# First-norm statistics taken a step ahead of their use, with the position network and weight halves reordered, in a fused transformer block

## The chip, the cores and the metric

One core of a Trainium2 chip runs the whole program. The metric is device time in microseconds (us) of one execution: 535.01 us is the median of three runs of the kernel before (533.98 to 538.1). Engines are TensorE (PE), VectorE (DVE), ScalarE (ACT) and GpSimd (POOL); SyncE (SP) issues most DMAs.

## The reference, cut to what matters

Input x has 32 sequences of 64 tokens with 256 channels, all in float32. The block is

```
xn  = layernorm(x) * g_norm                          # the first norm
q   = l2norm(xn @ Wq) * q_scale                      # 16 heads of 64
k,v = xn @ Wkv                                       # one key and value head, plus a null key and value
sim = 8 * q k^T + bias(i - j), masked                # bias: a small network over the 127 offsets
z   = layernorm(softmax(sim) v @ Wout) * g_out
x   = x + decayed linear attention of z (Wq, Wk, Wv, Wo)
x   = x + ffn(mixture of 8 experts and a shared one of x)
```

The position network takes an offset through two hidden layers of 256 (linear, layer norm, silu) to 16 values, one for each head. Layer norm and softmax are the usual ones.

## The kernel before

Two sequences make a tile of 128 tokens, so there are 16 tiles. The five engines run their own instruction streams, in order, and wait on semaphores that count what the others have finished. Attention is a software pipeline: each engine calls `body(i)` for i from -2 to 18. In step i tile i+1 is normed and projected, tile i gets its scores and softmax, and tiles i-1 to i-3 pass through the value product, the output projection, the second norm and the linear attention. Steps up to 3 and from 14 on are written out, the ones between are a loop. Functions in tables such as `before_sums` or the last argument of `pipeline` are run at one named step only, at one named place of the body. The order of work was written by hand, and an instruction that waits holds all that stands behind it on its engine.

The matmuls that need precision are done in three passes over an upper and a lower half of each operand (`split_passes`, L330 to L332). ScalarE writes upper halves (`_h`), VectorE writes the lower ones (`_l`) as the difference.

In one step the order is this. ScalarE writes the normalised tile xn (L688), TensorE transposes it (L1380), and the scores of tile i follow (L1398). VectorE adds the masked bias (L1024) and takes maxima (L1027), GpSimd subtracts them (L589), ScalarE takes exponentials (L740), VectorE sums them (den, L1063) and inverts, and a step later GpSimd multiplies (pr, L575) and TensorE transposes pr (L1423). Beside it TensorE projects tile i+1 in three banks (L330 to L332), ScalarE squares them (L723), VectorE sums (L1035), GpSimd takes the power -1/2 (rn, L594), VectorE scales (qn, L1057), and TensorE transposes qn (L1369) at the start of the next step.

The first norm needs mean and variance of each row of x. VectorE's `row_stats(n)` takes them for a group of tiles (`X_GROUPS`, L265), and GpSimd's `norm_rows(n)` turns them into scale and shift (L505 to L510). The groups are 1, 1, 2, 4, 4 and 4 tiles. VectorE takes group n at the end of the body of step n-2; GpSimd handles group n right behind that body, ahead of the next step's pr:

```python
                if isinstance(i, int) and FIRST_I < i < FIRST_I + len(X_GROUPS):
                    row_stats(i - FIRST_I)
```

The bias: `bias_table` on VectorE (L922) writes the network's 16 x 127 values, SP stores them to device memory as a table with one row for each offset and reads them back in three DMAs as the bias of a tile (L367 to L372), behind them loads the last twelve tiles of x (L373), and GpSimd adds the key mask (`mask_bias`, L558). GpSimd's `row_constants` and `late_constants` write constants for later stages; the last of these sets free SP's loads of `late` and of the first weight unit.

Weights of the output projection (`wout_lower`, L952), the folded value and output weights of the linear attention (`fold_vo`, `wvo_upper`, `wvo_lower`) and the folded query and key weights (`fold_qk`) are made once, in steps -1 and 0. Behind the pipeline come the routing of tokens to experts, the experts and the dense layers, each started by what the one before it finished.

## Time and profile before

| | |
|---|---|
| median of three runs | 535.01 us (533.98 to 538.1) |
| the profiled execution | 535.28 us, of which the span of the trace is 533.5 us |
| mean granted TensorE clock | 0.939 of full speed |
| TensorE busy | 459.1 us (86%) |
| VectorE busy | 340.5 us (64%) |
| GpSimd busy | 276.3 us (52%) |
| ScalarE busy | 258.6 us (48%) |

A busy time is the time in which an engine had an instruction in work, a share is of the span. The granted clock is the TensorE clock that the throttle allowed, 1.00 being 2.4 GHz. The span is one execution; 1.8 us of the profiled execution's time lie around it.

### The profile page before, as it was taken

To read this page: it belongs to the slowest core of one execution; us is meant where nothing else is said; L and a number is where in the kernel's file an instruction comes from. 1 tells how busy PE (TensorE), PEld (TensorE's weight loads), DVE (VectorE), ACT (ScalarE), POOL (GpSimd) and SP (SyncE) were. 2 spreads that over 40 slices of the span, in tenths; PEclk is the share of its full clock that TensorE was granted. 3 is DMA by queue.
4 is the path that set the end of the run, shared out by engine and by line. 5 is a ranking of instruction groups with operands and counts; after the bars stand their busy time and mean duration, and the time that the engine had idled before them with its cause. 6 is when DMAs were issued, how large, how long until landed. Compare 5 with 4: busy or idle time off the path is not lost.

```text
span 533.5 us, 11720 instructions
## 1 busy us (share of the span) xinstructions
PE 459.1 (86%) x3977; PEld 403.8 (76%) x3977; DVE 340.5 (64%) x832; ACT 258.6 (48%) x512; POOL 276.3 (52%) x302
## 2 busy tenths in 40 slices
PE   4843867869999999999999896499989579999997
PEld 2642765768888888888888785498989359898986
DVE  4845667748888888888856475657664524444522
ACT  4413536446566656566652422346565234453442
POOL 3566756858797988889750777400000523425100
PEclk9956879979999999999998998979999879999999
DMA  7560100640909191001010232265763212213011
GB/s 251 127 165 0 31 1 2 218 147 6 340 22 322 42 303 61 29 0 31 1 31 2 89 109 99 86 203 178 216 185 114 87 33 60 79 41 94 26 41 39
DMA packets 51647, 52.16 MB, mean 98 GB/s; under 512 B 6677, under 2 KB 49047, under 8 KB 51609
## 3 DMA queue, kind: packets, MB, share of 16 engines
q1 hardware_dynamic: 47988, 42.98, 25.5%
q0 software_dynamic: 3072, 8.39, 4.9%
q8 instruction: 23, 0.38, 0.3%
q10 hardware_dynamic: 548, 0.28, 0.2%
q14 instruction: 16, 0.12, 0.1%
HBM read 22.03 MB, written 29.62 MB: 97 GB/s over the span
## 4 chain that ended last, share of the span: by engine, by line
PE 45%; POOL 19%; issue 14%; DVE 12%; ACT 5%; DMA 3%; SPq 2%; POOLq 0%; DVEq 0%; ACTq 0%
PE bank L330 7%; PE bank L331 6%; PE bank L332 6%; POOL slot_x L603 6%; PE bank L335 4%; PE bank L336 4%; PE bank L1686 3%; DVE den L1063 2%; POOL sim L589 2%; POOL pr L575 2%; POOL rn L594 2%; DVE qn L1057 2%; ACT oT_h L736 2%; PE bank L1423 2%; PE bank L1398 2%
## 5 line engine op out<-in xcount | busy, mean ns | idle before, releaser
L612 POOL DMA_INDIRECT yg<-slot_y,yrow x32 | 34.2, 1067 | 121.0 <-DMA slot_y<-yb 76.6
L594 POOL TENSOR_TENSOR rn<-sc,half 128x6 f32<-128x6 f32 (+1 forms) x48 | 60.2, 1275 | 11.3 <-DVE sc L1038 10.3
L1279 DVE TENSOR_TENSOR hl<-hw,hh 128x512 fp32r<-128x512 f32 x32 | 22.2, 693 | 57.1 <-ACT hw L860 57.1
L858 ACT ACTIVATE hh<-bank,late 128x512 fp32r<-128x512 f32 x32 | 22.0, 688 | 53.5 <-PE bank L1686 42.0
L330 PE MATMUL bank<-wqkv_h,xnT_h 128*128 128x384 f32 x96 | 38.2, 398 | 7.0 <-DVE sim L1024 4.2
L589 POOL TENSOR_TENSOR sim<-sim,mx 128x1040 f32<-128x1040 f32 x16 | 30.9, 1933 | 17.6 <-DVE mx L1027 17.6
L575 POOL TENSOR_TENSOR pr<-pe,rden 128x1024 f32<-128x1024 f32 x16 | 30.4, 1903 | 14.9 <-DVE rden L1066 14.2
L603 POOL DMA_INDIRECT slot_x<-xs,posi x32 | 31.4, 981 | 11.2 <-issue 9.4
L335 PE MATMUL bank<-wout_h,oT_h 128*128 128x256 f32 x128 | 33.4, 298 | 3.7 <-DVE oT_l L1049 3.3
L1035 DVE TENSOR_REDUCE ss<-sq 128x6 f32<-128x384 f32 (+1 forms) x48 | 25.3, 528 | 16.4 <-ACT sq L723 16.1
L558 POOL TENSOR_TENSOR biasm<-bias,mneg 128x1040 f32<-128x1040 f32 x16 | 35.7, 2230 | 0.1
L331 PE MATMUL bank<-wqkv_l,xnT_h 128*128 128x384 f32 x96 | 35.1, 365 | 0.0
L332 PE MATMUL bank<-wqkv_h,xnT_l 128*128 128x384 f32 x96 | 34.6, 360 | 0.0
L335 PE MATMUL bank<-w_h,hh 128*128 128x256 f32 x128 | 32.6, 287 | 0.0
L723 ACT ACTIVATE sq<-bank 128x384 f32<-128x384 f32 (+1 forms) x48 | 22.7, 478 | 20.0 <-PE bank L332 19.9
L702 ACT ACTIVATE zn<-bank,nb,rs 128x256 f32<-128x256 f32 x16 | 9.0, 565 | 47.8 <-POOL nb L584 47.8
L336 PE MATMUL bank<-w_l,hh 128*128 128x256 f32 x128 | 32.0, 283 | 0.0
L336 PE MATMUL bank<-wout_l,oT_h 128*128 128x256 f32 x128 | 32.0, 287 | 0.0
L1049 DVE SCALAR_TENSOR_TENSOR oT_l<-bank,colsc,oT_h 128x512 fp32r<-128x512 f32 x32 | 22.6, 746 | 13.7 <-ACT oT_h L736 13.7
L1024 DVE TENSOR_TENSOR sim<-bank,biasm 128x65 f32<-128x65 f32 (+1 forms) x64 | 24.1, 422 | 9.7 <-PE bank L1398 5.6
L335 PEld LDWEIGHTS bank<-wout_h,oT_h 128*128 128x128 f32 x128 | 24.7, 193 | 6.2 <-issue 2.6
L330 PE MATMUL bank<-wu_h,bxT_h 128*128 x80 | 24.9, 312 | 2.5 <-DVE bxT_l L1228 2.5
(310 smaller groups left out, 1539.2 us busy)
## 6 DMA issues: line engine op xcount, KB each, us to landing
slot_x<-zrow SPq DMA_DIRECT2D x4, 4352.0 KB, 14.4
xq<-slot_x SPq DMA_DIRECT2D x40, 128.0 KB, 2.0
slot_y<-yb SPq DMA_DIRECT2D x20, 256.0 KB, 2.3
fstage<-in_f_W SPq DMA_DIRECT2D x4, 512.0 KB, 4.8
out<-p_all SPq DMA_DIRECT2D x8, 256.0 KB, 2.1
xs<-in_x SPq DMA_DIRECT2D x1, 1536.0 KB, 7.8
raw_out<-in_c_Wout SPq DMA_DIRECT2D x1, 1024.0 KB, 9.0
stage<-in_m_wgate SPq DMA_DIRECT2D x8, 128.0 KB, 2.1
```

Of the source, the lines that this page charges most:

```text
L330: e.matmul(dst, stat[0], mov[0], start=start, stop=False, **kw)
L331: e.matmul(dst, stat[0], mov[1], start=False, stop=False, **kw)
L332: return e.matmul(dst, stat[1], mov[0], start=False, stop=stop, **kw)
L335: e.matmul(dst, stationary, moving[0], start=start, stop=False, **kw)
L336: e.matmul(dst, stationary, moving[1], start=False, stop=False, **kw)
L558: e.tensor_tensor(biasm[:, :, :], bias[:, :, :], (mneg[:, i:i + 1, :] if isinstance(i, int) else mneg[:, bass.ds(i, 1), :]).to_broadcast([ ...
L575: e.tensor_tensor(pr[:, :].rearrange('p (h k) -> p h k', h=H), pe[:, :, 0:S], rden[:, :].rearrange('p (h o) -> p h o', o=1).to_broadcast([ ...
L589: e.tensor_tensor(sim[:, :, :], sim[:, :, :], mx[:, :].rearrange('p (h o) -> p h o', o=1).to_broadcast([P, H, NK]), ALU.subtract).then_inc ...
L594: e.tensor_tensor(rn[:, lo:hi], sc[:, lo:hi], half[:, lo:hi], ALU.pow).then_inc(sems['rn'], 1)
L603: e.indirect_dma_start(out=xdram.ap()[:, :], out_offset=bass.IndirectOffsetOnAxis(ap=posi[:, t, r:r + 1], axis=0), in_=xs[:, t, :], in_off ...
L612: e.indirect_dma_start(out=yg[:, g % 2, r, t, :], out_offset=None, in_=ydram.ap()[:, :], in_offset=bass.IndirectOffsetOnAxis(ap=yrow[:, g ...
L1035: e.reduce_sum(ss[:, lo:hi], sq[:, lo:hi, :], AX_X).then_inc(sems['ss'], 1)
```

## The change

`X_GROUPS` becomes 2, 2, 4, 4, 4 tiles. VectorE takes group 1 in step -1 behind the values, and groups 2, 3 and 4 in steps 0, 1 and 2 ahead of qn (`before_norms`). GpSimd handles group 1 behind the first mask add, together with the late constants, and groups 2, 3 and 4 in steps 1, 2 and 3 ahead of the subtraction of the maxima (`before_exponents`). The position network's second norm is taken ahead of the first tile's split, its transposes ahead of the first bank of the first projection, its output layer ahead of the second bank, and the bias table ahead of the first sums. ScalarE's first weight half moves ahead of the first tile's copy, its second silu ahead of the last weight half, and its exponential table load between the first two squares. The lower half of the output weights is made in two parts, one in step -1 and one in step 0. The key fold moves behind the values, the two one-column products of the value fold to the start, its upper half to step 1 and its lower half to step 2. TensorE gets a wait for that last half after step 2.

```diff
-        X_GROUPS = ((0, 1), (1, 2), (2, 4), (4, 8), (8, 12), (12, NT))
+        X_GROUPS = ((0, 2), (2, 4), (4, 8), (8, 12), (12, NT))
...
-                norm_rows(1)
                 e.tensor_copy(bias[:, :, S:NK], nullb.rearrange('p (h o) -> p h o', o=1)).then_inc(sems['pc'], 1)
                 e.wait_ge(sems['pc'], upto('pc'))
                 row_constants()
-                late_constants()
 
             def first_bias():
                 e.wait_ge(sems['ld_bias'], 16 * 3)
                 mask_bias(0)
+                norm_rows(1)
+                late_constants()
             after_keys = {0: first_bias}
 
+            before_exponents = {1: lambda: norm_rows(2), 2: lambda: norm_rows(3), 3: lambda: norm_rows(4)}
+
             def after_first_scores():
-                norm_rows(2)
                 e.wait_ge(sems['t_fold'], 3)
                 e.wait_ge(sems['a_wouth'], 1)
                 e.wait_ge(sems['t_mlp'], 3)
                 e.wait_ge(sems['v_rawqkv'], due(NB3))
 
             def mask_decay():
-                norm_rows(4)
                 e.wait_ge(sems['a_decay'], 3)
                 e.affine_select(out=decay[:, :], in_=decay[:, :], compare_op=ALU.is_gt, fill=0.0, base=0, pattern=[[-1, P]], channel_multiplier=1).then_inc(sems['pc'], 1)
...
-                norm_rows(3)
-                e.wait_ge(sems['v_lower'], 1)
+                e.wait_ge(sems['v_lower'], 2)
 
             def mask_bias(i):
                 e.wait_ge(sems['sim'], due(NS4 * i))
...
+                at_step(before_exponents, i)
...
-            pipeline(e, body, {-2: after_norm0, -1: after_first_projection, 0: after_first_scores, 1: after_second_scores, 2: mask_decay, 3: lambda: norm_rows(5)})
+            pipeline(e, body, {-2: after_norm0, -1: after_first_projection, 0: after_first_scores, 1: after_second_scores, 2: mask_decay})
             e.wait_ge(sems['st_zero'], 16 * ZPARTS)
             for b, (t0, n) in enumerate(BATCHES):
...
-            def before_first_squares():
+            def after_first_xn():
                 e.wait_ge(sems['ld_qkv'], 16 * 2)
                 qkv_upper(2)
+            after_xn = {-1: after_first_xn}
+
+            def before_first_squares():
                 e.wait_ge(sems['ld_q2'], 16 * 1)
                 qkv_upper(1)
+                silu(1)
                 qkv_upper(0)
-                silu(1)
+
+            def after_first_square():
+                e.activation(warm[:, 1:2], half[:, 0:1], ACT.Exp).then_inc(sems['a_warm'], 1)
+            after_keys_square = {-1: after_first_square}
 
             def wout_upper():
                 e.wait_ge(sems['ld_out'], 16 * 1)
...
-            before_squares = {-1: before_first_squares, 0: wvo_upper, NT: lambda: x_upper(1)}
-
-            def warm_exp():
-                e.activation(warm[:, 1:2], half[:, 0:1], ACT.Exp).then_inc(sems['a_warm'], 1)
+            before_squares = {-1: before_first_squares, 1: wvo_upper, NT: lambda: x_upper(1)}
 
             def decay_exp():
                 e.wait_ge(sems['v_decay'], 1)
...
+                at_step(after_xn, i)
...
+                        if m == 0:
+                            at_step(after_keys_square, i)
...
-            pipeline(e, body, {-1: lambda: [wout_upper(), warm_exp()], 0: decay_exp, 1: decay_log, 2: lambda: [decay_power(), wt_upper()], NT - 1: first_x, NT: lambda: router_exp(0), NT + 1: lambda: x_upper(2)})
+            pipeline(e, body, {-1: wout_upper, 0: decay_exp, 1: decay_log, 2: lambda: [decay_power(), wt_upper()], NT - 1: first_x, NT: lambda: router_exp(0), NT + 1: lambda: x_upper(2)})
             e.wait_ge(sems['x1'], due(NT))
...
+                for k in range(KD):
+                    e.tensor_tensor(col(GOS + k), col(GO + k), col(OSC), ALU.mult).then_inc(sems['vc'], 1)
+                    e.wait_ge(sems['vc'], upto('vc'))
+                position_stats(1)
+                lower_qkv(2)
+                position_scale(1)
             after_xn = {-1: after_first_xn}
 
             def before_first_sums():
-                lower_qkv(2)
-                position_stats(1)
                 lower_qkv(1)
-                position_scale(1)
                 lower_qkv(0)
+                bias_table()
 
             def bias_table():
...
-            before_second_sums = {-1: bias_table}
+            before_second_sums = {}
 
             def fold_qk():
                 e.wait_ge(sems['t_fold'], 1)
                 e.tensor_copy(woT[:, :, :], bank[6][:, :].rearrange('p (k n) -> p k n', k=KD)).then_inc(sems['v_fold'], 1)
                 e.wait_ge(sems['v_fold'], upto('v_fold'))
+
+            def fold_keys():
                 e.wait_ge(sems['t_fold'], 2)
                 for k in range(KD):
                     e.scalar_tensor_tensor(mqk[:, k, :], bank[7][:, k * D:(k + 1) * D], col(GO + k), goutr[:, :], ALU.mult, ALU.mult).then_inc(sems['v_fold'], 1)
...
-            def wout_lower():
+            def wout_lower(n):
                 e.wait_ge(sems['a_wouth'], 1)
-                e.tensor_tensor(wout_l[:, :, :], raw_out[:, :, :], wout_h[:, :, :].bitcast(F32), ALU.subtract).then_inc(sems['v_lower'], 1)
+                part = slice(n * HP // 2, (n + 1) * HP // 2)
+                e.tensor_tensor(wout_l[:, part, :], raw_out[:, part, :], wout_h[:, part, :].bitcast(F32), ALU.subtract).then_inc(sems['v_lower'], 1)
                 e.wait_ge(sems['v_lower'], upto('v_lower'))
 
             def decay_sum():
...
             def fold_vo():
-                for k in range(KD):
-                    e.tensor_tensor(col(GOS + k), col(GO + k), col(OSC), ALU.mult).then_inc(sems['vc'], 1)
-                    e.wait_ge(sems['vc'], upto('vc'))
                 e.wait_ge(sems['t_fold'], 3)
                 e.tensor_scalar(wvo_f[:, 0, :], bank[6][:, 0:D], col(GOS), None, ALU.mult).then_inc(sems['vc'], 1)
...
-            before_sums = {-1: before_first_sums, 0: lambda: [fold_vo(), wvo_lower()], 1: decay_sum, 2: decay_rate, 3: wt_lower, NT: lambda: x_lower(1), NT + 1: lambda: router_places(0)}
+            before_sums = {-1: before_first_sums, 0: fold_vo, 1: decay_sum, 2: lambda: [wvo_lower(), decay_rate()], 3: wt_lower, NT: lambda: x_lower(1), NT + 1: lambda: router_places(0)}
             before_lower = {LAST_I: lambda: x_lower(2)}
-            before_norms = {-1: fold_qk}
+            before_norms = {-1: fold_qk, 0: lambda: row_stats(2), 1: lambda: row_stats(3), 2: lambda: row_stats(4)}
+            after_v = {-1: lambda: [wout_lower(0), row_stats(1), fold_keys()], 0: lambda: wout_lower(1)}
 
             def row_stats(n):
                 t0, t1 = X_GROUPS[n]
-                e.wait_ge(sems[('ld_x0', 'ld_x0', 'ld_x1', 'ld_x2', 'ld_x2', 'ld_x2')[n]], 16 * 1)
+                e.wait_ge(sems[('ld_x0', 'ld_x1', 'ld_x2', 'ld_x2', 'ld_x2')[n]], 16 * 1)
                 for t in range(t0, t1):
                     last = e.bn_stats(stx[:, t - t0, :], xs[:, t, :])
                 last.then_inc(sems['mvx'], 1)
...
-                if isinstance(i, int) and FIRST_I < i < FIRST_I + len(X_GROUPS):
-                    row_stats(i - FIRST_I)
+                at_step(after_v, i)
 
             def split_dense(c):
...
-            pipeline(e, body, {-2: after_first_stats, -1: lambda: wout_lower(), NT - 1: lambda: x_lower(0), NT: after_values})
+            pipeline(e, body, {-2: after_first_stats, NT - 1: lambda: x_lower(0), NT: after_values})
             e.wait_ge(sems['x1'], due(NT))
...
+                if m == 0:
+                    hidden_transpose(1)
                 if m == 1:
-                    hidden_transpose(1)
-                if m == 2:
                     hidden_project(1)
                 e.wait_ge(sems['v_rawqkv'], due(m + 1))
...
+
+            def after_third_scores():
+                e.wait_ge(sems['v_lower'], 3)
 
```

In TensorE's stream `after_third_scores`, which waits for `v_lower` 3, is run after step 2, and a later wait for `v_lower` 3 becomes 4.

## Rows read from the trace of the kernel before

**Rows 1.** Stretches: from:to and length, busy us (instructions) by engine, PEclk, DMA share, GB/s.
```profile
24.00:128.00 104.00, 70.61 (x698) 61.20 (x701) 67.00 (x176) 45.78 (x92) 69.50 (x87) 0.80 0.26 76
128.00:270.00 142.00, 141.42 (x1690) 126.06 (x1694) 121.83 (x288) 89.74 (x188) 121.92 (x112) 1.00 0.33 109
```

**Rows 2.** TensorE in order of time, scores of steps 0 to 6: start, us, engine, line, tile.
```profile
30.46 2.01 PE L1398 MATMUL bank<-kh,qT 64*64 64x65 f32 x64 [0.31 <-ACT qT L694]
...
54.15 2.01 PE L1398 MATMUL bank<-kh,qT 64*64 64x65 f32 x64 [0.31 <-ACT qT L694]
...
68.49 1.16 PE L1398 MATMUL bank<-kh,qT 64*64 64x65 f32 x64
...
89.37 1.16 PE L1398 MATMUL bank<-kh,qT 64*64 64x65 f32 x64
...
112.42 2.01 PE L1398 MATMUL bank<-kh,qT 64*64 64x65 f32 x64
...
127.90 1.16 PE L1398 MATMUL bank<-kh,qT 64*64 64x65 f32 x64
...
141.80 1.16 PE L1398 MATMUL bank<-kh,qT 64*64 64x65 f32 x64
```

**Rows 3.** The chain of waits in step 0: start, us, engine, tile, line.
```profile
25.18 2.23 POOL nmx L505
...
32.67 0.13 POOL iota_e L499
32.88 2.21 POOL biasm L558
...
37.92 1.94 DVE colsc L966
```

**Rows 4.** All engines in order of time, from step 0 to step 1.
```profile
49.58 0.75 DVE L991 BATCH_NORM_STATS2 stx<-xs 128x6 f32<-128x256 f32 x2
...
52.18 0.60 ACT L688 ACTIVATE xn<-xs,nbx,rsx 128x256 f32<-128x256 f32 x1 [5.58 <-issue]
```

**Rows 5.** The chain of waits at steps 2 and 4.
```profile
68.07 1.41 DVE stx L991 x4
69.61 0.29 DVE mvx L996 x3
...
71.75 1.91 POOL pr L575
...
107.82 0.20 POOL nmx L505
...
109.34 0.21 POOL nbx L510
```

**Rows 6.** Waits from 24 to 128 us: who for whom, us in total, times, longest.
```profile
POOL nmx L505 <- DVE mvx L996: 14.7, 5, 3.9
```

**Rows 7.** All engines in order of time, single instructions of the start.
```profile
17.88 0.27 DVE L922 TENSOR_SCALAR relT<-bank,colsc 16x64 f32<-16x64 f32 x1 [1.12 <-PE bank L1309]
...
21.69 1.28 ACT L662 ACT_TABLE_LOAD   x1
...
24.22 1.35 SPq L372 DMA_DIRECT2D bias<-rel_scratch  x2
...
25.07 2.29 DVE L952 TENSOR_TENSOR wout_l<-raw_out,wout_h 128x2048 fp32r<-128x2048 f32 x1
```

**Rows 8.** DMA issues up to 60 us: tile, queue, KB each, us to landing.
```profile
xs<-in_x SPq DMA_DIRECT2D x1, 1536.0 KB, 7.8
...
rel_scratch<-relT SPq DMA_DIRECT2D x1, 256.0 KB, 5.4
...
bias<-rel_scratch SPq DMA_DIRECT2D x2, 128.0 KB, 4.1
```

**Rows 9.** The chain of waits in a projection of step 1: two neighbouring passes.
```profile
58.38 0.32 PE bank L331
58.70 0.18 PE bank L332
```

More of the change, by code:

```diff
@@ L1539, in first_x @@
                 e.wait_ge(sems['ld_late'], 16 * 2)
-                e.wait_ge(sems['v_lower'], 3)
+                e.wait_ge(sems['v_lower'], 4)
                 for t in range(NT):
@@ L1553, in _ @@
             before_values = {NT - 1: first_x, NT: lambda: logits(0)}
-            pipeline(e, body, {-1: after_first_projection, 0: after_first_scores, 1: after_second_scores, NT: lambda: logits(1)})
+            pipeline(e, body, {-1: after_first_projection, 0: after_first_scores, 1: after_second_scores, 2: after_third_scores, NT: lambda: logits(1)})
             e.wait_ge(sems['x1'], due(NT))
```

## The prediction, made before the change was run

> **What bounds the kernel now.** I read the stretches first. From 128 to 270 us TensorE is busy 141.42 of 142 us at a granted clock of 1.00; from 24 to 128 us it is busy 70.61 of 104 us at 0.80 [rows 1]. So the steady loop is full, and the filling of the loop is not. Next I read where the score matmuls (L1398) of each step start. Steps 5 to 6 are 13.90 us apart; steps 0 to 5 are 23.69, 14.34, 20.88, 23.05 and 15.48 us apart [rows 2]. Above five steps of 13.90 that is 27.9 us of excess. Everything behind step 5 follows from it in order, so what is saved ahead of step 5 should arrive at the end.
>
> The chain of waits tells where the excess lies. Before step 0's scores can be used, GpSimd works off the norm of tile 1 (held 2.23 us at its first instruction) and all constants, until 32.80, and only then adds the mask to the bias at 32.88 [rows 3]. After the maxima, VectorE folds the value-output product: its two one-column products wait 1.94 us from 37.92, the fold, its copy on ScalarE and its lower half follow, and only then the sums and reciprocal norms (rn) that the next tile needs [rows 3]. At the end of step 0 the statistics of tiles 2 and 3 start at 49.58, the normalised tile only at 52.18, and the scores of step 1 can't start before 54.15 [rows 2, 4]. At later steps the same pattern holds back pr: statistics from 68.07 to 69.90, then GpSimd's norm, then pr at 71.75 [rows 5]. At step 4 the norm takes 107.82 to 109.55 [rows 5]. GpSimd has stood idle for those statistics for 14.7 us in five waits, with pr queued behind each of the last three [rows 6].
>
> **The change part by part.** *Bias table.* Its rows leave VectorE at 17.88 to 18.15 [rows 7]. From the second transposes of the position network they now have one bank of projections in between as before, but start after the first split of the tile, which is itself pushed behind a weight half and the network's scale in VectorE's queue. From the same pieces I get about 16.1, 2.0 us earlier. The store lands 5.4 us after issue; SP issues the two later loads within 1.35 us behind the first [rows 7], and a load lands 4.1 us after its issue [rows 8]: 16.1 + 5.4 + 1.35 + 4.1 = 27.0. GpSimd is free by then, because the tile norm and the late constants now stand behind the mask add and only the row constants stand ahead of it. The mask add moves from 32.88 to 27.0: **5.9 us**. What is late next is this DMA round trip. Bounds: if the table is not earlier it lands at 29.0 and the gain is 3.9; a full 3 us earlier would give 6.9. The late constants now lie between mask add and exponent shift and set SP's loads of `late` and the first unit free at about the same time as before; they run beside the score addition and the maxima.
>
> *Statistics and norms.* They go a step ahead: the statistics stand ahead of qn on VectorE in steps 0, 1 and 2, the norms ahead of the exponent shift on GpSimd in steps 1, 2 and 3. The excess of 27.9 is what they, the fold and the slow refill cost now. Still to be paid:
> - Four statistics take 68.07 to 69.90 = 1.83 us [rows 5], and qn, then TensorE's transposes, queue behind them. In step 0 some 0.3 us lies under the third rn; 1.5 + 1.8 + 1.8 = **5.1**. Bounds 0 and 5.5.
> - The norms take 1.73 us [rows 5]. In steps 1 and 2 GpSimd waits for the maxima there anyway. In step 3 it has just split a weight unit and no slack is left; about 0.5 us remains, so **1.25** on the path. Bounds 0 and 1.73 in each of two steps.
> - The output-weight half was 2.29 us in one piece [rows 7], so I take 1.15 for a half (bounds 0.7 and 2.29). The first half lies under the wait for the bias. The second meets GpSimd's pr, below: **1.3**.
> - TensorE still cools in steps 0 and 1, since it waits for the bias and for the first rn. A projection pass takes 0.32 at the low of its two levels (1.2 GHz) and 0.18 at the high one [rows 9]; 18 passes differ by 2.6, a score group by 2.01 - 1.16 = 0.85 [rows 2]: **3.5**. Bounds 0 and, if step 2 stays low too, 6.1.
>
> *The contested half.* GpSimd's first norm instruction took 2.23 us while VectorE's weight half ran from 25.07 to 27.36, and 0.20 us at step 4 [rows 3, 5, 7]; the one-column products were likewise held while GpSimd shifted exponents [rows 3]. So I charge the second half with waiting for part of pr's 1.91 [rows 5]; without it the forecast is 1.3 us lower. The Trainium skill (GPSIMD Engine Reference, Key points) says that GpSimd shares its SBUF interfaces with VectorE and contends with VectorE instructions that have two SBUF inputs; by that rule both the half and the norms placed beside other such work would be held, and the trace agrees where it shows the pair.
>
> *The rest.* The first norm now takes two tiles: two tiles' statistics take 0.75 [rows 4], so I put the start 0.4 us later; the third bank still waits for the last lower half of the weights, and I leave its end where it is. The first weight half on ScalarE now stands ahead of the tile's copy; the load it waits for was there when that copy ended, so it costs at most its own two copies, beside TensorE's first hidden layer. The exponential's table load takes 1.28 us [rows 7] and fills ScalarE's wait between the first two squares, one bank apart; at worst it is 1.28 on a path that the third rn covers. The two one-column products run in VectorE's wait for the first split. The key fold behind the values lets qn go earlier, which TensorE's value fold mostly covers. The folded value's copies move to steps 1 and 2, where their reader waits after step 2. I count these together at 0.
>
> **Sum.** 5.9 + 27.9 - 5.1 - 1.25 - 1.3 - 3.5 = 22.7 us. By step: the mask add puts step 0 at 24.6 (30.46 - 5.9), then lengths of 18.9, 17.0, 15.7, 15.2 and 13.9 put the scores of step 5 at 105.3 against 127.90 [rows 2]. The profiled execution took 535.28 (span 533.5); that gives 512.6. The median of the three runs is 0.27 lower, so about 512.3.
>
> **The rivals.**
> - *Half gain.* The new order moves the wait into VectorE: statistics ahead of qn, weight halves held by GpSimd, TensorE at the low level through step 2. For it: VectorE and GpSimd are each busy two thirds of that stretch [rows 1]. With the bounds: bias 2.0 less, norm 2.2 more, half 1.1 more, clock 2.6 more, statistics 0.4 more: 8.3 less gain, so 14.4 and 521. A chance of 0.17.
> - *The gain is given back later.* If something behind the loop kept its own time (the fill of the expert slots, the unit loads), the end would stay near 535. Against: the unit loads wait for the units before them, and TensorE is full in the loop [rows 1]. 0.05.
> - *Slower.* VectorE's statistics for step 2 now stand in step 0 and need the load of the last twelve tiles, first needed two steps later before. It is issued behind the bias loads, and takes 7.8 us [rows 8]: about 23.6 + 7.8 = 31.4, some 6 us ahead of VectorE's arrival near 37.7. Each us that it lands past 37.7 costs one us, for qn, the sums and pr all queue behind it; past about 60 the whole gain is gone, and with a landing at 67 the kernel is 7 us slower, 542. 0.03.
> - *It doesn't do what it says.* If the bias round trip starts no sooner and the table's loads collide with that large load, only the steps gain: 22.7 - 5.9 = 16.8, about 518; it lies in the range and in the forecast's chance.
>
> **How the numbers follow.** The forecast with its bounds has 0.75: its best case adds the hidden norm (1.25), no contest (1.3), more of the statistics under rn (2) and a table 1 us earlier, so 28.2 and 507; its worst touches the half gain at 521. The range goes from 506 to 522 and leaves out the two last cases and the edges, together under 0.2. Below about 1% this kernel's measurement can't be told from no change; faster by over 1% (under 529.7) takes the first two cases and little from the third: 0.92; within 1%: 0.05; slower: 0.03.
>
> **What would show it.** Right: the mask add near 27 with GpSimd waiting for the bias loads; no GpSimd idle time for statistics at steps 1 to 4; pr right behind the reciprocal of its denominators; scores of steps 1 to 5 near 43.5, 60.5, 76.2, 91.4 and 105.3; statistics standing between oT_l and qn. Wrong: a long VectorE wait ahead of the statistics of step 0 (the load), score steps still above 17 us at steps 2 to 4, a granted clock near 0.5 after 60 us, or a loop step other than about 13.7.

## The result, and the profile after

The changed kernel takes 517.7 us (median of 10 runs, 515.25 to 520.01) against 534.77 us (10 runs, 533.31 to 542.57). The ratio is 0.968, with a 95% interval of 0.965 to 0.972: 17 us less. The forecast was 512.3, with a range of 506 to 522. The profiled execution took 517.7 us, with a span of 516.0, so span against span 17.5 us are gained. (Ratios in this document leave out executions more than 1.5% above the fastest of their kernel, among them three of the six of "decay rate moved" with the profiled one; medians and ranges hold all of them.)

The scores of the steps answer [rows 2]. TensorE in order of time, the score matmuls of steps 0 to 6 (start, us, engine, line, tile):

```profile
24.83 1.16 PE L1412 MATMUL bank<-kh,qT 64*64 64x65 f32 x64 [0.61 <-ACT qT L699]
...
43.26 2.01 PE L1412 MATMUL bank<-kh,qT 64*64 64x65 f32 x64 [0.35 <-ACT qT L699]
...
59.74 1.16 PE L1412 MATMUL bank<-kh,qT 64*64 64x65 f32 x64
...
76.29 1.16 PE L1412 MATMUL bank<-kh,qT 64*64 64x65 f32 x64
...
91.89 1.16 PE L1412 MATMUL bank<-kh,qT 64*64 64x65 f32 x64
...
105.47 1.16 PE L1412 MATMUL bank<-kh,qT 64*64 64x65 f32 x64
...
119.33 1.16 PE L1412 MATMUL bank<-kh,qT 64*64 64x65 f32 x64
...
242.40 1.16 PE L1412 MATMUL bank<-kh,qT 64*64 64x65 f32 x64
```

Step 5 starts 22.4 us earlier than in [rows 2], and steps 0 to 5 are 18.43, 16.48, 16.55, 15.60 and 13.58 us long. The last line is step 15. Before, that was

```profile
264.92 1.16 PE L1398 MATMUL bank<-kh,qT 64*64 64x65 f32 x64
```

so 22.5 us had been gained by the last step of the pipeline, and the span shows 17.5. From step 15's scores to the end the kernel now needs 516.0 - 242.4 = 273.6 us, against 533.5 - 264.9 = 268.6. **5.0 us were given back behind the pipeline.**

Where that happens is shown by GpSimd's scatters of tokens into the slots of the experts. There are two batches of 16, and in the kernel before all follow each other at 0.30 us. In the changed kernel, GpSimd in order of time, around the 17th:

```profile
294.15 1.08 POOL L603 DMA_INDIRECT slot_x<-xs,posi  x1 [0.30 <-issue]
299.62 0.96 POOL L603 DMA_INDIRECT slot_x<-xs,posi  x1 [4.39 <-DVE posi L1152]
300.89 1.27 POOL L603 DMA_INDIRECT slot_x<-xs,posi  x1 [0.30 <-issue]
```

GpSimd waits 4.39 us for the places of the second batch, which VectorE works out from the router's logits. VectorE itself waits for TensorE's last router matmul there:

```profile
290.09 0.29 DVE L1116 TENSOR_REDUCE lg<-bank 128x64 f32<-128x128 f32 x1 [3.36 <-PE bank L1509]
```

That is 47.7 us behind the start of step 15's scores; before, VectorE took the same logits 44.3 us behind it (309.19). The first scatter was still 22.5 us earlier (274.87 against 297.41); the 17th is 18.3 earlier (299.62 against 317.96). Why the logits came late stands in the stretches of the changed kernel (from:to and length, busy us and instructions by engine, granted clock, DMA share, GB/s):

```profile
284.40:286.40 2.00, 2.00 (x6) 1.17 (x4) 0.36 (x1) 0.00 (x0) 1.56 (x2) 0.50 0.31 107
...
288.40:290.40 2.00, 2.00 (x9) 1.99 (x10) 0.29 (x1) 0.00 (x0) 1.39 (x3) 0.50 0.20 72
...
292.40:294.40 2.00, 2.00 (x6) 1.52 (x6) 1.89 (x23) 0.60 (x1) 1.39 (x3) 0.50 0.18 66
```

TensorE is busy for all of these 10 us, but at a granted clock of 0.50, the lower of its two levels (1.2 GHz). Before, the stretch that corresponds to it ran at 1.00 throughout.

The first wait of the pipeline, single instructions of the start (all engines in order of time), answers [rows 3, 7]:

```profile
15.59 0.27 DVE L933 TENSOR_SCALAR relT<-bank,colsc 16x64 f32<-16x64 f32 x1
15.88 0.67 SPq L367 DMA_DIRECT2D rel_scratch<-relT  x1
...
21.93 1.35 SPq L372 DMA_DIRECT2D bias<-rel_scratch  x2
...
27.43 2.19 POOL L557 TENSOR_TENSOR biasm<-bias,mneg 128x1040 f32<-128x1040 f32 x1 [2.80 <-DMA bias<-rel_scratch]
```

The table is 2.3 us earlier and the mask add starts at 27.43 instead of 32.88, when the loads land: GpSimd has waited 2.80 us for them.

In the list of waits from 24 to 128 us, the 14.7 us of [rows 6] have no successor: GpSimd no longer waits for statistics at all. Its longest wait there is now for the reciprocals of the denominators (who for whom, us in total, times, longest):

```profile
POOL pr L574 <- DVE rden L1078: 7.4, 6, 2.5
```

The stretch that [rows 1] has from 24 to 128 us ends at 106 now. TensorE is busy 62.13 of 82 us there at 0.92:

```profile
24.00:106.00 82.00, 62.13 (x723) 54.09 (x725) 69.00 (x173) 44.46 (x90) 66.58 (x79) 0.92 0.31 93
106.00:248.00 142.00, 141.47 (x1674) 125.64 (x1666) 121.39 (x286) 89.77 (x188) 121.95 (x112) 1.00 0.33 109
```

The steady loop is what it was: full, at 1.00.

### The profile page after: what moved, and what is told of

The parts are those of the page before. It is cut to its first block, busy times and chain, and to the rows that moved or that the text cites. A ratio compares the mean times of both kernels' runs of the same rounds, so it can differ in the third digit from the quotient of the medians.

```text
span 516.0 us, 11716 instructions
## 1 busy us (share of the span) xinstructions
PE 455.9 (88%) x3977; PEld 402.5 (78%) x3977; DVE 342.8 (66%) x832; ACT 258.7 (50%) x512; POOL 275.7 (53%) x298
## 4 chain that ended last, share of the span: by engine, by line
PE 49%; POOL 16%; DVE 14%; issue 9%; DMA 5%; ACT 4%; SPq 2%; POOLq 0%; DVEq 0%; ACTq 0%
PE bank L330 8%; PE bank L331 7%; PE bank L332 7%; PE bank L335 4%; PE bank L336 4%; POOL slot_x L603 3%; POOL sim L589 3%; PE bank L1700 3%; POOL rn L594 2%; DVE den L1075 2%; POOL pr L574 2%; DVE qn L1069 2%; ACT oT_h L743 2%; POOL wu_l L561 2%; DVE oT_l L1061 2%
## 5 line engine op out<-in xcount | busy, mean ns | idle before, releaser
L330 PE MATMUL bank<-wqkv_h,xnT_h 128*128 128x384 f32 x96 | 37.1, 386 | 5.5 <-DVE sim L1036 5.5
L603 POOL DMA_INDIRECT slot_x<-xs,posi x32 | 32.4, 1014 | 15.2 <-issue 9.1
L336 PE MATMUL bank<-wout_l,oT_h 128*128 128x256 f32 x128 | 30.9, 281 | 0.0
```

The lines of the kernel that those rows point to most:

```text
L330: e.matmul(dst, stat[0], mov[0], start=start, stop=False, **kw)
L336: e.matmul(dst, stationary, moving[1], start=False, stop=False, **kw)
L603: e.indirect_dma_start(out=xdram.ap()[:, :], out_offset=bass.IndirectOffsetOnAxis(ap=posi[:, t, r:r + 1], axis=0), in_=xs[:, t, :], in_off ...
```

## The experiments

One table first. "Step 0" and "step 5" are the starts of their scores, "behind 15" is the span less the start of step 15's scores, and the clock is that granted in the 40 us that begin 20 us behind that start; all of the profiled execution.

| run | median us (range) | ratio to before, 95% | step 0 | step 5 | behind 15 | clock |
|---|---|---|---|---|---|---|
| before | 534.77 (533.31 to 542.57) | | 30.46 | 127.90 | 268.6 | 0.96 |
| before, second profile | 534.85 (one) | | 30.87 | 128.32 | 267.8 | 0.96 |
| changed | 517.70 (515.25 to 520.01) | 0.965 to 0.972 | 24.83 | 105.47 | 273.6 | 0.83 |
| changed, second | 515.67 (515.43 to 519.02) | 0.955 to 0.972 | 25.57 | 107.27 | 269.5 | 0.95 |
| changed, third | 516.29 (512.82 to 519.75) | 0.963 to 0.971 | 23.90 | 106.83 | 270.8 | 0.94 |
| bias alone | 530.71 (528.78 to 534.68) | 0.987 to 0.994 | 30.54 | 122.91 | 273.0 | 0.90 |
| statistics alone | 521.19 (516.39 to 521.70) | 0.965 to 0.978 | 25.35 | 108.55 | 273.8 | 0.77 |
| both halves early | 515.85 (515.07 to 517.35) | 0.961 to 0.968 | 24.10 | 105.34 | 271.0 | 0.91 |
| one-operand sum | 513.78 (512.59 to 520.68) | 0.955 to 0.962 | 24.98 | 106.67 | 268.7 | 0.96 |
| statistics last | 514.78 (511.86 to 517.85) | 0.952 to 0.971 | 25.19 | 105.71 | 267.5 | 0.96 |
| filler matmuls | 516.63 (515.86 to 517.57) | 0.956 to 0.972 | 25.06 | 106.28 | 270.9 | 0.90 |
| halves and sum | 517.02 (512.20 to 519.46) | 0.952 to 0.970 | 24.27 | 104.73 | 276.0 | 0.77 |
| decay rate moved | 517.95 (510.88 to 519.90) | 0.956 to 0.965 | 24.28 | 106.23 | 274.4 | 0.79 |
| norms last | 515.40 (514.67 to 516.97) | 0.963 to 0.967 | 24.33 | 110.25 | 268.0 | 0.96 |

The same kernel, profiled three times, has its step 5 between 105.5 and 107.3 us and its steps 0 to 5 in 80.6 to 82.9 us. So a difference under 2 us in a sum of steps says nothing; the length of one step, read with the instruction that makes it, does.

**Bias alone.** The kernel before with the position network's order and the mask add ahead of the late constants; groups, statistics, the folds, the exponential's table load and the output weights' lower half as before.

```diff
                 row_constants()
-                late_constants()
...
                 mask_bias(0)
+                late_constants()
```

> The kernel before with the bias part alone: position network and weight halves of the start in the new order, late constants behind the first mask add, the norm of tile 1 and all statistics as before. My theory: the bias lands near 27.4 as in the changed kernel, but GpSimd still has the norm of tile 1 and the row constants ahead of the mask add, so that add starts near 30.1 (32.88 before) and the kernel gains 2.8 us, 532 us, ratio 0.995. Rival, that the DMA round trip alone sets the mask add: 27.4, a gain of 5.5 us, 529 us, ratio 0.990.

Step 5 came 5.0 us earlier, and the median is 4.6 us under that of the kernel before on the same chip (535.29). The mask add is near the place that I gave it (30.43 against 30.1); the time lies between the two theories. GpSimd in order of time:

```profile
25.26 2.23 POOL L505 TENSOR_TENSOR nmx<-mvx,fixed 128x1 f32<-128x1 f32 x1 [3.12 <-DVE mvx L1001]
...
30.43 2.21 POOL L558 TENSOR_TENSOR biasm<-bias,mneg 128x1040 f32<-128x1040 f32 x1
```

The mask add waits for no DMA: GpSimd itself is late, because the norm of tile 1 with its wait of 3.12 us still stands ahead. The scores of step 0 stay where they were and the gain shows one step later: step 0 is 19.41 us long instead of 23.69. Why that is more than the 2.45 us of the mask add is not shown.

**Statistics alone.** The kernel before with the new groups, statistics and norms a step ahead; the position network as before.

```diff
+            before_norms = {-1: fold_qk, 0: lambda: row_stats(2), 1: lambda: row_stats(3), 2: lambda: row_stats(4)}
+            before_exponents = {1: lambda: norm_rows(2), 2: lambda: norm_rows(3), 3: lambda: norm_rows(4)}
```

> The kernel before with the groups, the statistics and the norms alone in their new places; position network, weight halves and value fold as before. My theory: this is the bulk. The mask add then waits for the bias loads only (29.0, gain 3.9); the steps give 27.9 less 5.1 for statistics ahead of qn, 1.25 for the norm of step 3, 3.5 for the low clock and 2.9 for the value fold that still stands ahead of the sums: 19 us earlier at the scores of step 5 (near 109), 516 us, or up to 521 where the clock falls later as in the changed kernel. Rival, that the reordered start and the halves carry half of the gain: scores of step 5 near 116, 525 us.

Step 5 came 19.35 us earlier: the bulk. (The new groups and the earlier place were not tried apart.) GpSimd in order of time:

```profile
30.86 2.19 POOL L557 TENSOR_TENSOR biasm<-bias,mneg 128x1040 f32<-128x1040 f32 x1 [4.17 <-DMA bias<-rel_scratch]
```

Now GpSimd is early and the table is late. Either part alone moves the mask add by 2.0 to 2.5 us, both together by 5.45: two waits ended at nearly the same time, and taking one away leaves the other.

**Both halves early.** The changed kernel with the second half of the output weights' lower part also in step -1.

```diff
-            after_v = {-1: lambda: [wout_lower(0), row_stats(1), fold_keys()], 0: lambda: wout_lower(1)}
+            after_v = {-1: lambda: [wout_lower(0), row_stats(1), fold_keys(), wout_lower(1)]}
```

> The changed kernel with both output-weight halves in step -1, where VectorE waits for the bias anyway, instead of one in step 0. My theory: the second half no longer meets pr; VectorE's 2.66 us there and GpSimd's longer unit split go, the length from scores 0 to scores 2 falls by about 1.3 us, ratio to the changed kernel 0.9975. Rival, that scores and not VectorE are late in step 1: no change in those lengths.

In the changed kernel the half does meet pr (VectorE and GpSimd in order of time):

```profile
42.04 0.25 DVE L1078 RECIPROCAL rden<-den 128x16 f32<-128x16 f32 x1
42.55 1.90 POOL L574 TENSOR_TENSOR pr<-pe,rden 128x1024 f32<-128x1024 f32 x1 [0.99 <-DVE rden L1078]
42.87 2.66 DVE L966 TENSOR_TENSOR wout_l<-raw_out,wout_h 128x1024 fp32r<-128x1024 f32 x1
44.41 2.80 POOL L561 TENSOR_TENSOR wu_l<-stage,wu_h 128x768 fp32r<-128x768 f32 x1
45.56 0.42 DVE L1025 TENSOR_TENSOR xnT_l<-bank,xnT_h 128x256 fp32r<-128x256 f32 x1
```

It takes 2.66 us where its twin took 1.23, and then GpSimd's own split of a weight unit takes 2.80 instead of 1.81. pr stands right behind the reciprocal of its denominators. Moved to step -1 the half takes 1.22, step 1 shrinks to 15.50 us, but xnT_l starts 0.76 later in step 0 (27.14 against 26.38), step 0 takes 20.01, and step 5 is where it was. How much of the longer step 0 is the half's is not shown, for the third profile of the changed kernel has 20.05 there without it. Taking the half out of the conflict gave nothing in the sum that can be measured.

**One-operand sum.** The changed kernel with the log-decay sum and its sign change in one instruction with one tensor operand.

```diff
-                e.tensor_tensor(col(LND), col(LNA), col(MXN), ALU.add).then_inc(sems['vc'], 1)
-                e.wait_ge(sems['vc'], upto('vc'))
-                e.tensor_scalar(col(LND), col(LND), -1.0, None, ALU.mult).then_inc(sems['v_decay'], 1)
+                e.tensor_scalar(col(LND), col(LNA), col(MXN), -1.0, ALU.add, ALU.mult).then_inc(sems['v_decay'], 1)
```

> The changed kernel with the one-column sum of the decay rate (L958, a product of two tensor operands that took 1.58 us while GpSimd subtracted maxima) written as one instruction with a single tensor operand and a column scalar. My theory: it is no longer held by GpSimd, takes 0.2 us, and the length from scores 2 to 3 falls by about 1.4 us (16.55 to 15.1). Rival, that any VectorE instruction is held at that place: it takes 1.5 us again and nothing moves.

The reason for it stands in step 2 of the changed kernel, VectorE in order of time:

```profile
64.03 0.23 DVE L953 TENSOR_SCALAR decay<-decay 128x128 f32<-128x128 f32 x1
64.29 0.15 DVE L955 TENSOR_SCALAR colsc<-colsc 128x1 f32<-128x1 f32 x1
64.47 1.58 DVE L958 TENSOR_TENSOR colsc<-colsc 128x1 f32<-128x1 f32 x1
66.09 0.15 DVE L960 TENSOR_SCALAR colsc<-colsc 128x1 f32<-128x1 f32 x1
66.28 0.49 DVE L1047 TENSOR_REDUCE ss<-sq 128x5 f32<-128x320 f32 x1
```

and GpSimd's beside it:

```profile
64.07 1.97 POOL L589 TENSOR_TENSOR sim<-sim,mx 128x1040 f32<-128x1040 f32 x1
67.12 1.17 POOL L594 TENSOR_TENSOR rn<-sc,half 128x5 f32<-128x5 f32 x1 [1.08 <-DVE sc L1050]
```

An addition of two columns takes 1.58 us: it starts while GpSimd subtracts the maxima and ends when GpSimd does. The sums and the first reciprocal norm stand behind it. With one tensor operand, in the experiment:

```profile
66.11 0.23 DVE L953 TENSOR_SCALAR decay<-decay 128x128 f32<-128x128 f32 x1
66.17 1.97 POOL L589 TENSOR_TENSOR sim<-sim,mx 128x1040 f32<-128x1040 f32 x1
...
66.57 0.21 DVE L958 TENSOR_SCALAR colsc<-colsc 128x1 f32<-128x1 f32 x1
```

it is not held, and step 2 is 15.65 us long in both kernels with this edit, against 16.55, 17.50 and 16.56 in three profiles of the changed kernel. 0.9 us are shown for the step; the medians can't tell them. Step 5 is no earlier in this profile (106.67), for its step 1 took 18.53 us instead of 16.48 to 17.14: twelve of the 18 passes of the projection there started 0.32 us apart, at a granted clock of 0.50, and in the changed kernel's first profile all of them ran at 1.00. Halves and sum (below) and both halves early are the cleaner pair: step 1 took 15.54 and 15.50 us in them, step 2 15.65 and 16.64.

**Statistics last.** The changed kernel with the statistics of groups 2 to 4 at the end of steps 0, 1 and 2, behind the weight half, and not ahead of qn; the norms as changed.

> The changed kernel with the statistics of groups 2 to 4 back at the end of VectorE's body, still a step ahead of their use; GpSimd's norms stay ahead of the exponent shift. My theory: what paid is that GpSimd no longer stands in front of pr; where VectorE takes the statistics only chooses whether qn or the next score addition waits 1.8 us, so within 1.5 us of the changed kernel. Rival, that the place ahead of qn is needed: scores of step 5 5 us later, 522 us.

Steps 0 to 5 take 80.5 us, against 80.6 to 82.9. Where VectorE takes the statistics makes no difference that shows, as long as GpSimd finds them ready.

**Changed, second.** No edit, another execution.

> The changed kernel once more, for another profile. If TensorE's low clock from 284 to 294 us is fixed by this order of work, it comes again at the same place and costs about 5 us behind step 15; if it varies from execution to execution, its place and length differ and the time follows it.

The 17th scatter follows the 16th without a wait, and the end is 4.1 us nearer to step 15's scores than in the first profile. The stretch at 0.50 isn't there:

```profile
264.20:304.20 40.00, 36.97 (x228) 32.30 (x228) 24.71 (x111) 10.71 (x21) 22.68 (x26) 0.95 0.22 74
```

against, in the first profile of the changed kernel,

```profile
262.40:302.40 40.00, 35.89 (x196) 31.46 (x197) 21.64 (x105) 9.45 (x19) 20.86 (x23) 0.83 0.19 66
```

So the 5.0 us belong to an execution, not to the program alone. Step 2 showed the same conflict in another place (VectorE and GpSimd in order of time):

```profile
65.41 1.93 POOL L589 TENSOR_TENSOR sim<-sim,mx 128x1040 f32<-128x1040 f32 x1
65.43 1.99 DVE L953 TENSOR_SCALAR decay<-decay 128x128 f32<-128x128 f32 x1
```

Here GpSimd started 0.02 us ahead of VectorE and it was the 128-column maximum (0.23 us in the other profile) that waited.

**Filler matmuls.** The changed kernel with 20 matmuls of 256 columns, which nothing reads, on TensorE ahead of the first ranks of the routing.

> The changed kernel with 20 matmuls more (256 columns each, into an unused part of a bank, read by nothing) where TensorE stands idle from 267.6 to 270.3 waiting for the first routing. My theory: TensorE's clock fell to the low level at 270 and again at 284 because it stood idle there; filled, it stays high, the second half of the routing comes up to 5 us earlier, 512.5 us. Rival, that the fall at 284 has nothing to do with that idle time: the low stretch from 284 to 294 stays and the time is that of the changed kernel or up to 2 us more.

They ran from 273.14 us for 2.6 us, behind the idle time and not in it, because TensorE waits there for a tile of the linear attention that stands ahead of them. The time is that of the changed kernel, and the clock still fell three times between 8 and 62 us behind step 15's scores. This says nothing on the idle time; that more matmuls at that place do not help is all that it shows.

**Halves and sum.** Both edits above in one kernel.

> The changed kernel with both halves early and the one-operand decay sum together. If the two holds are separate and both on the path, the sum of their gains: scores of step 5 near 102.8 and 515 us; if one only moves the wait to the other, no more than the larger of the two.

Step 5 is the earliest of all, 104.73, but not the 102.8 of the sum; the stretch behind step 15 is the longest, 276.0, at a granted clock of 0.77. No gain in time is shown.

**Decay rate moved.** The changed kernel with the one-operand sum, the whole decay rate moved ahead of qn in step 2, and the last statistics moved to that step's end.

```diff
-            before_norms = {-1: fold_qk, 0: lambda: row_stats(2), 1: lambda: row_stats(3), 2: lambda: row_stats(4)}
-            after_v = {-1: lambda: [wout_lower(0), row_stats(1), fold_keys()], 0: lambda: wout_lower(1)}
+            before_norms = {-1: fold_qk, 0: lambda: row_stats(2), 1: lambda: row_stats(3), 2: decay_rate}
+            after_v = {-1: lambda: [wout_lower(0), row_stats(1), fold_keys()], 0: lambda: wout_lower(1), 2: lambda: row_stats(4)}
```

> The changed kernel with the decay-rate sum in its one-operand form and all three decay instructions moved out of step 2's way ahead of the sums, to the wait for the third reciprocal norm ahead of qn; the statistics of the last group go to the end of step 2. My theory (the three instructions meet GpSimd's subtraction of the maxima, and whichever of them meets it is held until it ends: the one-column sum 1.58 us in the changed kernel's first trace, the 128-column maximum 1.99 in its second): step 2 loses both the hold and their own 0.6, so its length goes from 16.55 to about 15.0, the scores of step 5 start near 104, and the median lies 1 to 2 us under that of the changed kernel run beside it. Rival (they are held behind GpSimd's powers there too, and delay qn by as much): a length of 15.7 to 16.5, and no difference in time. If a stretch at a granted clock of 0.5 behind step 15 falls differently in the two profiles, only the medians and the scores count.

Step 2 was 15.48 us, nearer to the rival's 15.7 than to my 15.0. Step 5 started at 106.23 and not near 104, and the median is 517.95 against 516.29 of the changed kernel beside it, not 1 to 2 us less. The decay instructions were not held any more (0.22, 0.15 and 0.21 us at 71.5), but the first scaling of the sums met the subtraction instead, for 1.06 us. So instructions with one tensor input can be held too: this scaling, and the 128-column maximum of the changed kernel's second profile. Others were not: the sum with one tensor operand ran in 0.21 us beside the same subtraction. What tells them apart these runs do not show.

**Norms last.** The changed kernel with GpSimd's norms of groups 2 to 4 behind the bodies of steps 1 to 3 again, ahead of the next pr; the statistics stay a step ahead.

```diff
-            before_exponents = {1: lambda: norm_rows(2), 2: lambda: norm_rows(3), 3: lambda: norm_rows(4)}
+            before_exponents = {}
```

> The changed kernel with GpSimd's norms of groups 2, 3 and 4 put back behind the bodies of steps 1, 2 and 3, ahead of the next pr, as before the change; their statistics stay a step ahead. My theory (what paid was that GpSimd no longer waits for statistics in front of pr; the norms' own 1.73 us lie under the wait for den): GpSimd waits 0 for statistics, the scores of step 5 start within 1.5 us of 105.5, step 3 is some 1 us shorter and the steps before it at most 1 longer each, time 514 to 518. Rival (the place of the norms ahead of the subtraction paid): each of three steps up to 1.7 longer, step 5 near 110, time near 521.

Both theories hold in part. GpSimd waits 0 us for statistics, and step 5 still starts 17.7 us earlier than before the change. But it is 3.0 to 4.8 us later than in the changed kernel, and steps 3 and 4 are 0.8 and 1.6 us longer (16.39 and 15.15). At the start of step 4, VectorE and GpSimd in order of time:

```profile
90.82 0.20 POOL L505 TENSOR_TENSOR nmx<-mvx,fixed 128x4 f32<-128x4 f32 x1
...
91.24 0.25 DVE L1080 RECIPROCAL rden<-den 128x16 f32<-128x16 f32 x1
...
92.84 1.90 POOL L576 TENSOR_TENSOR pr<-pe,rden 128x1024 f32<-128x1024 f32 x1 [0.31 <-issue]
```

pr could start at 91.5 and is held 1.3 us by the norm. Yet the time is not longer than the changed kernel's, for its stretch behind step 15 is 268.0 us, with the clock at 0.96.

**Changed, third.**

> The changed kernel once more, as the measure for the two above on one chip: median 515 to 518. My theory of the 5 us that the changed kernel's first profile lost behind step 15 (TensorE at a granted clock of 0.50 for 10 us, in some executions): the time behind the start of step 15's scores is 268 to 276 us and falls with the mean granted clock of the 40 us that begin 20 us later, on the line of the nine other profiles (0.96: 267.5 to 268.7; 0.90 to 0.91: 271 to 273; 0.77 to 0.83: 273.6 to 276). Rival (the loss belongs to the order of the changed kernel): a wait of 4 to 6 us ahead of the 17th scatter whatever the clock.

270.8 us at 0.94, on the line, and no long wait ahead of the 17th scatter.

**Before, second profile.**

> The kernel before once more, for a second profile of it. My theory (the low stretches behind step 15 come in executions of either kernel, and the first profile of before happened to have few): the scores of steps 0 to 5 within 1.5 us of the first profile's, and a time behind step 15's scores anywhere from 268 to 276 us that follows the granted clock. Rival (only the changed order has them): 268.6 again with a clock of 0.96 there.

267.8 us at 0.96. Both profiles of the kernel before lie at the short end, which is what the rival named; with two it isn't settled. The executions without a profile say more. Of the 25 of the kernel before that ran beside the experiments, 18 took 532.4 to 536.7 us at a mean granted clock of 0.936 to 0.942, as both profiles did (0.939), and 7 took 538.8 to 542.9 us at 0.921 to 0.926. So the kernel before has executions too that are longer at a lower clock; where in them the clock is low is not shown.

**What the low stretches follow.** Over the 14 profiles, from 8 to 62 us behind step 15's scores, the granted clock falls from 1.00 to 0.50 in 29 places. One fall comes after 2.74 us of idle TensorE (the changed kernel's first profile); two other profiles have 2.74 and 2.75 us of idle time there and no fall behind it. The other 28 begin 1.1 to 3.4 us behind the start of a run of 16 router matmuls, of 16 and 8 columns; at 1.00 such a run takes 1.7 us from its first start to its last. There are four such runs in that stretch, so half of the 56 are met or followed by a fall. The third run, some 39 to 43 us behind step 15's scores, decides most: without a fall there or at the next run, the rest of the kernel takes 267.5 to 269.5 us (6 profiles); with a fall of 3.4 us at one of them or at both, 270.8 to 273.0 (4 profiles); and where the clock does not come back before the next run, so that this run takes 3.2 us instead of 1.7, it stays low for 10 to 14 us and the rest takes 273.6 to 276.0 (4 profiles).

The changed kernel, TensorE in order of time, on both sides of that fall:

```profile
283.43 0.26 PE L1508 MATMUL bank<-wt_hl,x1B_h 128*128 128x16 f32 x1
283.54 0.25 PE L1509 MATMUL bank<-wt_hl,x1B_l 128*128 128x8 f32 x1
...
283.96 0.39 PE L331 MATMUL bank<-x1A_l,wu_h 128*128 128x512 f32 x1
...
284.87 0.63 PE L331 MATMUL bank<-x1A_l,wu_h 128*128 128x512 f32 x1
...
286.48 0.38 PE L1508 MATMUL bank<-wt_hl,x1B_h 128*128 128x16 f32 x1
286.71 0.35 PE L1509 MATMUL bank<-wt_hl,x1B_l 128*128 128x8 f32 x1
```

The same pass takes 0.39 and 0.63 us, and the router matmuls of the next run start 0.22 apart instead of 0.11. TensorE had no idle time between. It does stand idle for 0.52 us until 1.4 us ahead of the third run, but in all 14 profiles, with a fall behind it or without.

## Why the prediction was right or wrong, point by point

- **The mask add**: forecast 27.0, measured 27.43, limited by the DMA round trip as said. The two experiments show that neither the earlier table nor the freed GpSimd would have done it alone. Right in mechanism, 0.45 us off.
- **The steps**: forecast 18.9, 17.0, 15.7, 15.2 and 13.9 us, step 5 at 105.3; measured 18.43, 16.48, 16.55, 15.60 and 13.58, step 5 at 105.47. The agreement of the sum is partly luck, for its terms were off in both directions; the next points say how.
- *Statistics ahead of qn* were charged 5.1. In step 0 they end at 39.47 and the third reciprocal norm at 39.39, so they cost 0.1 there; in steps 1 and 2 they put qn 1.6 us behind it each. That is 3.3, and taken at the end of the steps they cost no more.
- *Norms* were charged 1.25 in step 3 alone. There the maxima were ready and the norm cost 1.6; in step 2 it ended 0.7 behind the maxima, in step 1 0.25. That is 2.5. At their old place they cost more (norms last).
- *The low clock* was charged 3.5. Twelve of the 18 passes of step 0's projection started 0.32 us apart at a granted clock of 0.50, the other six 0.18 apart at 1.00, and the scores of step 1 took 2.01 us. At the prediction's own prices that is 1.7 and 0.85, so 2.5. (Its 2.6 for 18 passes should be 2.5: 18 times 0.14.) From 45.6 us to the end of the loop the clock was 1.00.
- *The contested half* was charged 1.3. The conflict came as forecast (2.66 us instead of 1.23), but in the profile without it the maxima started no sooner (47.37 against 47.36), for there the second tile's scores were late.
- *The rest, counted at 0*, missed one thing. The decay rate stood in front of step 2's sums before as well, where its two-column sum took 0.16 us. Now the value fold's lower half stands ahead of it, and it falls beside GpSimd's subtraction of the maxima. One instruction is held until GpSimd ends. That is about the 0.85 by which step 2 was longer than forecast: without the hold it took 15.65. The Trainium skill (GPSIMD Engine Reference, Key points) lists, beside instructions with two SBUF inputs, those that run in a two-port mode as contending with GpSimd; the trace agrees for the two-column sum (1.58 us) and shows the 128-column maximum of one input held as well (1.99 us).
- **"Everything behind step 5 follows from it in order, so what is saved ahead of step 5 should arrive at the end."** This is the step that failed. The order held: the gain was 22.4 us at step 5 and 22.5 at step 15. But I took the 268.6 us behind it for a constant. It is 267.5 to 276.0 over the profiles, by how long TensorE runs at the lower of its levels. The sum of 22.7 had no term for it; it was worth -5.0 in the profiled execution. The medians of the three sets of executions of the changed kernel are 17.1, 19.6 and 18.5 us less than those of the kernel before beside them, so they lack 3.1 to 5.6 of the 22.7. One of the signs of being wrong, a granted clock near 0.5 after 60 us, did come, but only behind the pipeline, where the prediction did not look for it. The rival of a gain given back later was right about the place, the fill of the expert slots, but for a fifth of the gain and by another cause than a resource that keeps its own time. The granted clock was read for the loop alone, not behind it.
- **The load of the last twelve tiles** was no danger: VectorE's statistics in step 0 start at 37.66 with no wait.

What stays open is why one run of narrow matmuls is followed by a fall and the next isn't, and whether the changed order makes falls more likely. Both profiles of the kernel before lack the fall at the last two runs; of ten of the changed order and its variants six have it, four don't; and so have the two kernels with one part of the change. The kernel before has longer executions at a lower clock too, as said above. Nor is any of the variants shown to beat the changed kernel. The one-operand sum has the lowest median, 513.78; its interval (0.955 to 0.962) lies below two of the three of the changed kernel (0.965 to 0.972 and 0.963 to 0.971) and within the third (0.955 to 0.972), and none of the three is known to be from the same chip.

## What to carry to other kernels

Take a statistic one step earlier than its reader, and a wait that held a whole queue is gone; where the other engine then takes it matters little. Where two waits end together, cost the pair, and look in the order of the moved instructions for what each will now stand beside. A gain at the end of a pipeline is a gain in time only if what follows keeps its length, so read the clock of that stretch, in more than one execution, before adding it up.

## What the runs showed of the hardware

- TensorE's granted clock fell from 1.00 to 0.50 while it had an instruction in work all the time, behind 16 matmuls of 16 and 8 columns (the changed kernel's first profile, at 284.4 us). The longest such stretch of the changed kernel lasted 10 us, and what lay behind step 15's scores took 4.1 us longer than in its second profile, which has no such stretch.
- A VectorE addition of 128 x 1 with two tensor inputs took 1.58 us beside a GpSimd instruction of 1.97 (the changed kernel's first profile) and 0.16 us without it (its second). The reverse happens too: GpSimd's 128 x 4 product took 0.67 us instead of 0.20 when VectorE's split of 128 x 512 ran beside it (second profile). In these pairs the one that started second was held: VectorE's 128-column maximum took 0.23 us where it started 0.04 ahead of GpSimd's subtraction, and 1.99 where it started 0.02 behind.
